# Seven half products for pairs of tiles in the mix of a fused graph kernel on one Trainium2 core

### What does this kernel compute?

```python
xn = layernorm(x)                                  # x: [1250, 768] f32
x = x + gnn(xn, W1, ..., W2, ..., b2) + mix(xn, Wq, ..., Wo, bo)
x = x + ffn(layernorm(x))                          # 4 experts, top 1

def mix(h, ...):
    ...                                            # 12 heads, qp, kp: exponentials of projections
    ctx = qkv / (normalizer + 1e-6)
    return ctx @ Wo + bo

def gnn(h, ...):                                   # two attention layers over 41250 edges
    h = relu(gat_layer(h, W1, a_src1, a_dst1, b1))
    return gat_layer(h, W2, a_src2, a_dst2, b2)
```

### Which lines change?

Tiles 0 and 1 are computed as before. The other eight form four pairs; the four blocks of a pair (two tiles by two halves of the contraction) are multiplied with the four blocks of M in seven half products, with four sums of blocks of M made once (`mix_T`) and four row sums for each pair (`mix_S`), and the parts are put together by VectorE out of four PSUM banks, with one copy by ScalarE. GpSimd adds the bias to x before VectorE needs it, in place, in six buffers that also hold the result. The buffers of the turned tiles become four. The sums of M's blocks take the place in memory that held W2, so W2 is loaded when the last product of the mix is done. VectorE's order behind the mix is changed too: the first sum over the attention and the scores of the second batch stand ahead of the sums of W2.

```diff
+        mix_T1, mix_T2, mix_T3, mix_T4 = (cut(AT_S1 + SUM * n, 3, HALF) for n in range(4))
+        mix_S = [cut(AT_A + K * D + 3 * R * n, 3, R) for n in range(4)]
+        SINGLE, PAIRS = 2, T // 2 - 1
...
 @block.gpsimd
+                pool.wait_ge(bold, 32)
+                nc.gpsimd.tensor_tensor(bb_row[:R], bb_row[:R], bo_row[:R], ALU.add).then_inc(bsum, 1)
...
+                def add_bias(t):
+                    if t % 2 == 0:
+                        pool.wait_ge(x5ld[t // 2 % 3], t // XB * 32 + (32 if t + 2 < T else 16 + 16 * len(ROWS)))
+                    nc.gpsimd.tensor_tensor(xm[t % XB][:R], xm[t % XB][:R], bb_row[:R], ALU.add).then_inc(x_b, 1)
+                for t in range(4):
+                    add_bias(t)
                 pool.wait_ge(g1.y_mm, 3 * B)
                 pool.wait_ge(g2.row_s_ld, 16)
...
+                for t in range(4, T):
+                    add_bias(t)
-                pool.wait_ge(es4, 4 * B)
+                pool.wait_ge(mix_p, SINGLE + 7 * PAIRS)
                 pool.dma_start(W2_s, W2.rearrange("(k p) n -> p k n", p=P)).then_inc(w2ld, 16)
...
 @block.scalar
+                def copy_mix_part(i):
+                    act.wait_ge(mix_p, SINGLE + 7 * i + 1)
+                    act.wait_ge(m_b, SINGLE + 2 * i)
+                    nc.scalar.activation(mix_U2[:R], ps[:R, MIX_A, 0:HALF], ACT.Copy).then_inc(mix_c, 1)
...
 @block.vector
                 def add(t):
...
-                    nc.vector.tensor_tensor(halves(xa[t % 4][:R]), halves(xe[t % 3][:R]), ps[:R, bank:bank + 2, 0:HALF], ALU.add).then_inc(m_a, 1)
-                    dve.wait_ge(m_a, t + 1)
-                    nc.vector.tensor_tensor(xa[t % 4][:R], xa[t % 4][:R], bb_row[:R], ALU.add).then_inc(m_b, 1)
+                    nc.vector.tensor_tensor(halves(xm[t][:R]), halves(xm[t][:R]), ps[:R, bank:bank + 2, 0:HALF], ALU.add).then_inc(m_b, 1)
+                def mix_row_sums(i):
...
+                    A11, A12, A21, A22 = (mTe[t % 4][:, 3 * r:3 * r + 3, :] for t in (low, high) for r in range(2))
+                    S1, S2, S3, S4 = mix_S
+                    nc.vector.tensor_tensor(S1, A21, A22, ALU.add).then_inc(mix_s, 1)
+                    dve.wait_ge(mix_s, 4 * i + 5)
+                    nc.vector.tensor_tensor(S2, S1, A11, ALU.subtract).then_inc(mix_s, 1)
+                    nc.vector.tensor_tensor(S3, A11, A21, ALU.subtract).then_inc(mix_s, 1)
+                    dve.wait_ge(mix_s, 4 * i + 6)
+                    nc.vector.tensor_tensor(S4, A12, S2, ALU.subtract).then_inc(mix_s, 1)
...
+                mix_weight_sums()
+                add(0)
+                mix_row_sums(0)
+                add(1)
                 dve.wait_ge(bsum, 1)
-                add(0)
                 dve.wait_ge(g2.row_s_ld, 16)
-                for t in range(T):
-                    g2.best_dve(dve, t)
-                    dve.wait_ge(g2.best_found, t + 1)
-                    if t in (1, 5):
-                        add(1 + t // 5)
+                best_of(0, 1)
+                mix_second_and_fourth(0)
+                best_of(2)
+                mix_high_right(0)
+                best_of(3)
+                mix_low_left(0)
+                best_of(4)
+                mix_low_right(0)
+                mix_row_sums(1)
+                mix_high_left(0)
+                best_of(5, 6)
...
                 g2.shift_dve(dve)
-                add(3)
-                add(4)
+                mix_low_right(1)
+                mix_row_sums(2)
+                mix_high_left(1)
...
                 g2.first_score_dve(dve)
-                add(5)
+                mix_second_and_fourth(3)
+                mix_high_right(3)
                 g2.att_dve(dve, 0)
-                for t in range(6, T):
-                    add(t)
+                mix_low_left(3)
+                mix_low_right(3)
+                mix_high_left(3)
...
+                g2.z_dve(dve, 0)
+                g2.score_dve(dve, 1)
                 dve.wait_ge(w2ld, 16)
                 dve.wait_ge(g2.best_found, T)
                 g2.weight_sums_dve(dve)
-                g2.z_dve(dve, 0)
-                g2.score_dve(dve, 1)
...
 @block.tensor
+                def mix_pair(i):
...
+                    mix_product(MIX_A, A11, B11, True, False)
...
+                    pe.wait_ge(mix_s, 4 * i + 6)
+                    mix_product(MIX_B, S2, mix_T2, True, True)
...
+                    mix_product(MIX_C, S1, mix_T1, True, False)
...
+                    mix_product(MIX_D, S3, mix_T3, True, False)
+                    pe.wait_ge(mix_c, i + 1)
+                    mix_product(MIX_A, A12, B21, False, True)
+                    pe.wait_ge(mix_s, 4 * i + 8)
+                    pe.wait_ge(mix_u, 7 * i + 2)
+                    mix_product(MIX_C, S4, B22, False, True)
+                    pe.wait_ge(mix_u, 7 * i + 3)
+                    mix_product(MIX_D, A22, mix_T4, False, True)
...
-                for t in range(T):
+                for t in range(SINGLE):
...
                     mix_tile(t)
...
+                for i in range(PAIRS):
+                    mix_pair(i)
+                pe.wait_ge(mix_u, 7 * PAIRS - 2)
```

More of the change, by code:

```diff
@@ L1084, in gps_layer @@
         SUM = 3 * HALF
-        mTe = [cut(AT_R + N * 4, K, R)] + [cut(AT_T + K * R * u, K, R) for u in range(2)]
+        mTe = [cut(AT_R + N * 4, K, R)] + [cut(AT_T + K * R * u, K, R) for u in range(3)]
         seven_sums = ([W1_s[:, 0:3, HALF:D]] + [cut(at, 3, HALF) for at in (AT_T, AT_T + SUM, AT_Q)]
@@ L1088, in gps_layer @@
         W2_s = cut(AT_S1, K, D)
-        xe = [cut(AT_T + 2 * K * R, D)] + [cut(AT_WQ + D * u, D) for u in range(2)]
-        xa = [cut(AT_WQ + D * (2 + u), D) for u in range(4)]
+        XB = 6
+        xm = [cut(AT_WQ + D * u, D) for u in range(XB)]
+        mix_T1, mix_T2, mix_T3, mix_T4 = (cut(AT_S1 + SUM * n, 3, HALF) for n in range(4))
+        mix_S = [cut(AT_A + K * D + 3 * R * n, 3, R) for n in range(4)]
+        mix_U2, mix_U4 = (cut(AT_Q + D + HALF * n, HALF) for n in range(2))
         bb_row = cut(AT_A + K * D + 2 * K * R, D)
@@ L1161, in gps_layer @@
         M_mm, M_rd = sem("m_in_psum"), sem("m_ready")
-        mld = [sem(f"mT_loaded{u}") for u in range(3)]
+        mld = [sem(f"mT_loaded{u}") for u in range(4)]
         bold, bsum = sem("bo_b2_loaded"), sem("biases_added")
         x2_back, w2ld = sem("x2_back"), sem("w2_loaded")
-        x5ld = [sem(f"x5_loaded{u}") for u in range(3)]
-        xa_st = [sem(f"xa_stored{u}") for u in range(4)]
-        m_mm, m_a, m_b = sem("mix_in_psum"), sem("mix_added"), sem("bias_added")
+        x5ld = [sem(f"x5_loaded{u}") for u in range(XB // 2)]
+        xa_st = [sem(f"xa_stored{u}") for u in range(XB // 2)]
+        m_b, x_b = sem("mix_added"), sem("bias_added")
+        mix_s, mix_p, mix_c, mix_u = sem("mix_sums"), sem("mix_in_psum"), sem("mix_part_copied"), sem("mix_parts_added")
+        SINGLE, PAIRS = 2, T // 2 - 1
         f1ld, wgld = sem("ffn_w1_loaded"), sem("gate_rows_loaded")
@@ L1174, in gps_layer @@
         MIX_BANKS = (0, 3)
+        MIX_A, MIX_B, MIX_C, MIX_D = 0, 1, 3, 4
         rt, rt_c, rt_oh, rk_mm, rk_rd, at_rd, n_mm, n_rd = (
@@ L1192, in gps_layer @@
         HOOKED, HOOK_BANKS = T - 2, (6, 4)
-        ES2_AFTER, TURN2_AFTER = 0, 4
+        ES2_AFTER, TURN2_PAIR = 0, 2
         def pair_of(t):
@@ L1215, in load_x @@
                 def load_x(t):
+                    if t >= XB:
+                        sp.wait_ge(xa_st[t // 2 % 3], 32)
                     if t + 1 < T:
-                        sp.dma_start(xe[t % 3], x[t * R:t * R + P, :]).then_inc(x5ld[t % 3], 16)
+                        sp.dma_start(xm[t % XB], x[t * R:t * R + P, :]).then_inc(x5ld[t // 2 % 3], 16)
                     else:
                         for lo, hi in ROWS:
-                            sp.dma_start(xe[t % 3][lo:hi], x[t * R + lo:t * R + hi, :]).then_inc(x5ld[t % 3], 16)
+                            sp.dma_start(xm[t % XB][lo:hi], x[t * R + lo:t * R + hi, :]).then_inc(x5ld[t // 2 % 3], 16)
                 def store_mT(t):
@@ L1236, in _, with load_mT @@
                     sp.wait_ge(mT_st[g], 16 * MT_GROUP.count(g))
-                sp.dma_start(mTe[0], mT_d[0]).then_inc(mld[0], 16)
+                def load_mT(t):
+                    sp.dma_start(mTe[t % 4], mT_d[t]).then_inc(mld[t % 4], 16)
+                load_mT(0)
                 sp.wait_ge(g1.o_mm, 2 * B)
-                sp.dma_start(mTe[1], mT_d[1]).then_inc(mld[1], 16)
-                load_x(0)
+                load_mT(1)
                 sp.dma_start(bo_row, bo.partition_broadcast(P)).then_inc(bold, 16)
@@ L1242, in _ @@
                 sp.dma_start(bb_row, b2.partition_broadcast(P)).then_inc(bold, 16)
[L1243 to L1258, removed]
-                    load_x(t)
@@ L1260, in _ @@
-                sp.wait_ge(m_mm, T)
+                load_x(0)
+                load_mT(2)
+                load_mT(3)
+                for t in range(1, 4):
+                    load_x(t)
```

(190 more changed lines are left out.)

2 lines of the change are left out of this document (1 added, 1 removed).

### What did one profiled run look like?

One profiled execution on the slowest core, in us unless ns is written; L12 is line 12 of the kernel. 1 busy time (PEld: TensorE's weight loads), 2 busy tenths in 40 slices (PEclk: granted clock), 3 DMA queues, 4 the chain that ended last, 5 costly groups with the idle time before them and its releaser, 6 DMA issues.

```text
span 969.3 us, 11240 instructions
## 1 busy us (share of the span) xinstructions
PE 931.0 (96%) x4266; PEld 654.2 (67%) x4266; DVE 587.0 (61%) x1022; ACT 209.6 (22%) x354; POOL 69.2 (7%) x118
## 2 busy tenths in 40 slices
PE   7999999999799999999999999999999999999995
PEld 6565666666465667778778655577877879566663
DVE  2779855652668696635745465555888777672222
ACT  4110222222244343223121101102302121021220
POOL 1110000000000000000000010000000000323231
PEclk9999999999989999999999999999999999999999
DMA  9993400000500231000000199340220309924340
GB/s 282 350 267 98 1 2 1 1 1 2 189 28 21 101 131 48 33 1 33 33 0 33 25 330 363 124 163 16 81 81 17 97 17 340 338 87 135 123 129 30
DMA packets 42884, 100.59 MB, mean 104 GB/s; under 512 B 8004, under 2 KB 18745, under 8 KB 42576
## 3 DMA queue, kind: packets, MB, share of 16 engines
q1 hardware_dynamic: 31360, 63.25, 20.8%
q0 software_dynamic: 4688, 20.87, 6.3%
q10 hardware_dynamic: 6784, 15.75, 4.4%
HBM read 76.59 MB, written 30.15 MB: 110 GB/s over the span
## 4 chain that ended last, share of the span: by engine, by line
PE 65%; DVE 5%; ACT 2%; DMA 1%; issue 1%; POOL 0%; DVEq 0%; ACTq 0%; POOLq 0%
PE ps L942 26%; PE ps L1004 11%; PE ps L144 11%; PE ps L2099 5%; PE ps L2077 5%; PE ps L960 3%; PE ps L2061 1%; PE ps L1945 1%; ACT mem L885 1%; DMA cc_d<-mem 1%; DVE mem L897 1%; DVE top L1549 0%; DMA mem<-cc_d 0%; DVE mem L1546 0%; PE ps L1931 0%
## 5 line engine op out<-in xcount | busy, mean ns | idle before, releaser
L144 PE MATMUL ps<-mem 128*125 128x384 f32 (+1 forms) x960 | 328.0, 494 | 6.3 <-DVE mem L1657 2.0
L144 PEld LDWEIGHTS ps<-mem 128*125 128x125 f32 x960 | 176.9, 189 | 125.8 <-issue 13.3
L942 PE MATMUL ps<-mem 125*128 125x250 f32 x1200 | 256.6, 374 | 2.0 <-DVE mem L1657 1.1
L942 PEld LDWEIGHTS ps<-mem 125*128 125x128 f32 x1200 | 226.7, 189 | 29.8 <-DVE mem L1657 1.7
L1004 PE MATMUL ps<-mem 128*125 128x384 f32 x336 | 112.0, 488 | 0.0
L1004 PEld LDWEIGHTS ps<-mem 128*125 128x125 f32 x336 | 61.8, 187 | 43.9 <-issue 3.0
L885 ACT ACTIVATE mem<-mem,es 125x250 f32<-125x250 f32 x100 | 42.7, 492 | 166.7 <-DVE mem L897 69.1
L2099 PE MATMUL ps<-mem 128*128 x156 | 53.5, 493 | 1.7 <-DVE mem L1845 1.0
L2077 PE MATMUL ps<-mem 128*128 x156 | 52.4, 485 | 0.0
L456 DVE TENSOR_TENSOR mem<-mem 128x2560 f16<-128x2560 f16 (+1 forms) x50 | 50.9, 1080 | 0.0
L911 DVE TENSOR_REDUCE z_part<-mem 125x250 f32<-125x2500 f32 x10 | 45.8, 4577 | 0.1
(11 more groups left out here) (247 smaller groups left out, 887.5 us busy)
## 6 DMA issues: line engine op xcount, KB each, us to landing
mem<-L_ffn_W SPq DMA_DIRECT2D x8, 1152.0 KB, 12.4
mem<-L_gnn_W SPq DMA_DIRECT2D x3, 2304.0 KB, 21.4
x_d<-mem ACTq DMA_DIRECT2D x10, 384.0 KB, 2.4
xa_d<-mem ACTq DMA_DIRECT2D x10, 384.0 KB, 5.1
mem<-x_d POOLq DMA_DIRECT2D x5, 768.0 KB, 9.2
mem<-xa_d SPq DMA_DIRECT2D x10, 384.0 KB, 3.9
mT_d<-mem SPq DMA_DIRECT2D x10, 375.0 KB, 2.6
mem<-mT_d SPq DMA_DIRECT2D x10, 375.0 KB, 6.6
```

Of the source, the lines that this page charges most:

```text
L144: last = nc.tensor.matmul(ps[:R, bank + a, 0:HALF + a * more], lhs[:, k, :], w[:, k, a * HALF:(a + 1) * HALF + a * more], start=(k == 0), ...
L942: last = nc.tensor.matmul(ps[:, n, k % 2 * 2 * R:(k % 2 + 1) * 2 * R], x_all[:R, j, k * P:(k + 1) * P], att[:R, j, :], start=(j == 0), sto ...
```

### How fast was the old version?

| | us |
|---|---|
| time, median of 3 runs | 966.49 (964.21 to 967.28) |
| time of the profiled execution | 970.98 |
| its span in the trace | 969.3 |
| TensorE busy (matmul) | 931.0 (96%) |
| VectorE busy | 587.0 (61%) |
| ScalarE busy | 209.6 (22%) |
| GpSimd busy | 69.2 (7%) |
| mean granted TensorE clock | 0.991 of full speed |

### Did it help?

The edit cost 0.71% of the run time.

| | before | after |
|---|---|---|
| time, median, us | 966.88 (4 runs, 964.21 to 968.28) | 974.44 (4 runs, 972.98 to 974.87) |
| ratio | | 1.0071, 95% interval 1.0050 to 1.0093 |
| time of the profiled execution | 970.98 | 974.05 |
| its span | 969.3 | 972.3 |
| first product of the mix to first aggregation matmul | 553.53 to 636.33: 82.80 | 553.07 to 639.00: 85.93 |

What follows compares the result with a forecast made beforehand. The prediction took TensorE to bound the mix, so work it no longer executes comes off the end. Its terms, -7.8 - 1.9 + 2.5 + 1.0 = -6.2 us, gave 960.2 us, range 955.5 to 965.5.

Steps and rivals of the forecast that it cites:

- Twenty-four instructions fewer, 7.8 us: TensorE in the mix: each pair needs 21 half matmuls instead of 24, dropping 24 instructions at 0.324 us, 7.8 us less.
- 1.9 us from the stop of 1.98 and the slow matmuls behind it: TensorE in the mix: stop and slower 72 matmuls cost 3.8 us together; half expected to return elsewhere, so 1.9 us less.
- Nine half additions and four row sums a pair at 0.55 us: VectorE in the mix: 7.2 us added per pair, 29 in all, said to fit; new TensorE stops put at 2.5 us.
- The 19 us that were to go away or move: VectorE in the mix: 19 us of whole-row additions were to disappear or move to GpSimd, making room for added work.
- W2 late by 1 us: Start of layer two: W2's load and sums need 28.5 us against TensorE's 27.6 of other work, so about 1 us more.
- The strongest way to slower: Mix: a late VectorE addition stops TensorE some 3 us every pair, W2 lands 4 late; about 973 us; slower given 0.09.
- the four terms: The whole forecast sum: -7.8 fewer instructions, -1.9 old stop, +2.5 new stops, +1.0 late W2, together -6.2 us.

### Why was the prediction wrong?

The prediction said 960.2 us and faster; it was 974.44, slower by 7.6 us, or 0.7%.

The main cause of the measured outcome is GpSimd's ten additions of the bias to x. With them left out, and nothing else changed, the kernel took 960.88 us, 13.6 less (its result then lacks the bias). For the most part they did not cost by being waited for: with ten like additions into a row that nobody reads, the kernel took 970.06 us, so 9.2 of the 13.6 came back, and in the trace of the changed kernel none of VectorE's idle time in the mix is ended by GpSimd. Whether the other 4.4 us are due to these additions being shorter, 2.05 us against 2.46, is open. They cost by slowing VectorE: beside them a row sum took 2.0 to 2.2 us instead of 0.55, a search for maxima 2.84 and 2.95 instead of 1.46, a weight sum 2.86 instead of 1.36. Over the whole mix, from the kernel without these additions to the changed one, the searches went from 14.6 to 18.3 us, the row sums from 8.7 to 12.5, and with 1.5 for the weight sums, 0.9 for the scores and 0.9 for the additions of a finished half to x, VectorE spent 10.8 us more on the same instructions. TensorE waits for VectorE in every pair, and between the same two kernels its stops went from 2.4 to 11.6 us. The Trainium skill, "SBUF — State Buffer", section "Who interferes with whom", has this rule: a VectorE instruction with two SBUF inputs contends with a GpSimd instruction that reads SBUF, for VectorE's second read port is also GpSimd's only one, and the one that comes second waits for the whole instruction of the other. The trace agrees in which instructions suffer (two SBUF inputs do, 0.55 to 2.0 us; one input in PSUM does not, 0.94 and 0.56), and in how late they are: the row sums, the weight sum and the searches just named by 1.4 to 1.6 us each, about the length of one addition of GpSimd with little or nothing beside it, 1.54 to 1.82 us.

One measured time is not explained by this. In the kernel before, with its ten whole products and W2's early load, the same move of the bias to GpSimd took the median from 967.26 to 972.94 us, although VectorE had room. The one trace of it, of an execution at 969.15 us, shows 1.4 us of stop through slowed scores; what cost the rest is not settled.

Point by point:

- *Twenty-four instructions fewer, 7.8 us.* This held: 216 instead of 240 in the mix, at 0.33 us where nothing stops them (21.58 us for 66).
- *1.9 us from the stop of 1.98 and the slow matmuls behind it.* This was read from one profiled execution that took 970.98 us, 4 us over the median. With only the load of W2 and VectorE's order behind the mix changed, the profiled mix had no such stop and was 3.9 us shorter, but the time was 966.11 us, only 1.2 less than before. So the stop was probably hardly in the median that the forecast started from; why it came in the profiled execution is not settled.
- *Nine half additions and four row sums a pair at 0.55 us, whole-row additions "go away or move to GpSimd", 2.5 us of new stops.* This step failed. It counted what VectorE was rid of and put GpSimd's ten additions at nothing, without a reason. The durations of 0.55 us came from a kernel in which GpSimd adds no rows. Without its additions the stops were 2.4 us, the size forecast, though 1.5 of them come with the last pair and only 0.4 at the first; with them 11.6. The 19 us that were to go away or move are 17.2, since tiles 0 and 1 keep their additions of 1.9.
- *W2 late by 1 us.* The size was about right and the path was not. W2 landed 15.1 us after its issue, not 23.1, at 654.1. The sums made of it began at 660.30: VectorE first waited 9.9 us for the gate rows of the next layer, until 650.98, and then had the first sum over the attention and the scores of the second batch to do. The second product in layer two was held for 0.46 us. The late load with this order, in the kernel before, gained 1.2 us.
- *The strongest way to slower: VectorE's chain holds a bank in every pair, about 973 us.* The stops came as it says, 11.6 us against 12, but from slowed instructions and not from one late addition in each pair, and its 4 us for a late W2 did not come; that its time is within 2 us of the measured one is in part luck. It was given 0.09. What would have raised the chance is that GpSimd and VectorE were to work on SBUF at once for the first time in this stage (in the mix before, GpSimd only issued loads).

The sum of the four terms was right but for the missing one: -6.2 us was forecast (from 966.49 that is 960.3, not 960.2), and without the bias additions the kernel is 6.4 us under the one before, measured beside it. That agreement is in part luck, since the term for the old stop was mostly not there to be gained. GpSimd's additions put 13.6 us on top. Nor did the rest of the change pay once VectorE did the additions, in the one order that was tried: the kernel took 967.64 us against 967.69.

### What carries over to other kernels?

Before a piece of work is moved from VectorE to GpSimd, look at what VectorE does beside it: if it is instructions with two inputs in SBUF, each can slow the other as here, and the move can cost more than it frees (ten additions of 0.95 us on VectorE became 10.8 us of slowed instructions there and 13.6 us of time). VectorE's additions with one input in PSUM were not slowed, so GpSimd's share may do less harm beside those, or where VectorE idles; no run tried that. And when a stop in a single profile is part of a forecast, compare that execution's own time with the median first.

### What did the runs show of the hardware that was not expected?

- A float32 addition of 125 x 768 took 0.95 us on VectorE and 1.54 to 1.82 us on GpSimd with little or nothing beside it; four in a row beside VectorE's sums took 9.77 us, 2.44 each. So both sides are slowed.
- The search for maxima, a custom VectorE instruction with two inputs in SBUF, is slowed like the plain ones: over 1250 columns it took 2.84 and 2.95 us instead of 1.46. Ten scores took 5.1 us instead of 4.2, with two additions of GpSimd beside the first few.
- A stop can cost more than its own length, through TensorE's clock. Behind the stop of 1.75 us in the changed kernel, the granted clock was 0.72 of full speed in the mean from 609 to 615 us, so part of it at the lower of its two levels, 1.2 instead of 2.4 GHz, and 66 instructions took 23.27 us. Without GpSimd's additions the stop there was 0.55 us, the clock stayed at 1.00, and the same 66 took 21.58. It does not follow every stop: behind those of 2.18 us (before 571.00) and 2.04 us (before 634.57) in the changed kernel the clock stayed at 1.00. Answers of the trace for TensorE, first of the changed kernel, then without the additions (stretch, its length, busy us, granted clock, DMA share, GB/s):

```profile
609.00:615.00 6.00, 5.74 (x13) 0.72 0.34 134
```

```profile
598.00:604.00 6.00, 5.66 (x18) 1.00 0.54 208
```
